# Top-k of a sparse attention layer: the two lists step by step beside one another, and the orders of all engines set anew

**Profiler page.** One profiled execution on the slowest core, in us unless ns is written; L12 is line 12 of the kernel. 1 busy time (PEld: TensorE's weight loads), 2 busy tenths in 40 slices (PEclk: granted clock), 3 DMA queues, 4 the chain that ended last, 5 costly groups with the idle time before them and its releaser, 6 DMA issues.

```text
span 1225.4 us, 16848 instructions; the slowest of 8 cores (1207.7 to 1225.4 us)
## 1 busy us (share of the span) xinstructions
PE 1139.3 (93%) x5832; PEld 526.7 (43%) x5832; DVE 637.2 (52%) x937; ACT 569.7 (46%) x561; POOL 253.6 (21%) x343
## 2 busy tenths in 40 slices
PE   6899999999799975899999899899999999999995
PEld 2554443345344433344445344344444444444442
DVE  3729989602789998546875324224335224443200
ACT  1348878634656856456889443502224112225000
POOL 0641011041544445111221443000000000000000
PEclk9799999999989988799999999999999999999998
DMA  9798566634967868789854996565211672104730
GB/s 291 246 191 287 186 227 245 236 137 174 286 229 241 273 224 260 252 249 301 277 173 129 294 296 179 168 137 144 98 69 36 144 184 85 69 35 83 163 99 34
DMA packets 104051, 227.63 MB, mean 186 GB/s; under 512 B 55840, under 2 KB 55840, under 8 KB 91680
## 3 DMA queue, kind: packets, MB, share of 16 engines
q0 software_dynamic: 25120, 138.47, 35.6%
q1 hardware_dynamic: 70688, 72.36, 21.4%
q10 hardware_dynamic: 8160, 15.73, 3.9%
HBM read 188.83 MB, written 29.36 MB: 178 GB/s over the span
## 4 chain that ended last, share of the span: by engine, by line
PE 58%; DVE 21%; DMA 9%; issue 6%; ACT 2%; POOL 2%; SPq 1%; DVEq 0%; POOLq 0%; ACTq 0%
PE psA L916 15%; PE psA L928 15%; PE psA L957 9%; PE psC L957 9%; DVE t L1753 5%; PE psA L858 4%; DVE fh L1756 4%; DMA ut<-scr_tu 3%; PE psC L894 3%; DMA xs<-x 3%; DVE fl L1764 1%; DVE t L1767 1%; DVE t L1762 1%; DMA dt<-scr_td 1%; PE psA L794 1%
## 5 line engine op out<-in xcount | busy, mean ns | idle before, releaser
L916 PE MATMUL psA<-gt,qx 128*128 128x512 fp8e4 x1024 | 245.2, 383 | 11.3 <-DMA ut<-scr_tu 11.3
L928 PE MATMUL psA<-ut,qx 128*128 128x512 fp8e4 x1024 | 243.0, 380 | 0.5 <-DVE h L1877 0.5
L1327 ACT ACTIVATE sg<-psA,sclg 128x512 f32<-128x512 f32 x128 | 87.4, 684 | 303.6 <-PE psA L916 303.3
L1877 DVE SCALAR_TENSOR_TENSOR h<-psA,sclu,sg 128x512 f32<-128x512 f32 x128 | 95.8, 750 | 232.7 <-PE psA L928 198.7
L916 PEld LDWEIGHTS psA<-gt,qx 128*128 128x128 bf16 x1024 | 99.8, 98 | 131.9 <-issue 17.3
L928 PEld LDWEIGHTS psA<-ut,qx 128*128 128x128 bf16 x1024 | 100.3, 98 | 122.1 <-issue 3.4
L821 PE MATMUL psA<-xn_fm,qx 128*128 128x512 bf16 x512 | 116.3, 383 | 3.4 <-ACT S_sb L1234 2.3
L957 PE MATMUL psC<-dt,k_fm 128*128 128x512 fp8e4 x512 | 113.0, 382 | 5.9 <-DMA dt<-scr_td 5.9
L957 PE MATMUL psA<-dt,k_fm 128*128 128x512 fp8e4 x512 | 111.2, 379 | 0.0
L334 POOL TENSOR_SCALAR stg<-stg,wm,wnm 128x2048 f32<-128x2048 f32 x48 | 100.0, 2084 | 37.8 <-DMA stg<-wd_r 18.0
L1241 ACT ACTIVATE stg<-stg 128x2048 f32<-128x2048 f32 x48 | 91.3, 1903 | 1.5 <-DMA stg<-wg_r 1.1
(11 more groups left out here) (155 smaller groups left out, 1242.3 us busy)
## 6 DMA issues: line engine op xcount, KB each, us to landing
stg<-wg_r POOLq DMA_DIRECT2D x32, 1024.0 KB, 7.2
stg<-wu_r POOLq DMA_DIRECT2D x32, 1024.0 KB, 6.6
stg<-wd_r POOLq DMA_DIRECT2D x32, 1024.0 KB, 9.3
gt<-scr_tg SPq DMA_DIRECT2D x17, 512.0 KB, 6.5
ut<-scr_tu SPq DMA_DIRECT2D x17, 512.0 KB, 7.5
xs<-x SPq DMA_DIRECT2D x16, 512.0 KB, 6.1
x2r<-x SPq DMA_DIRECT2D x16, 512.0 KB, 6.6
scr_x<-x2r SPq DMA_DIRECT2D x16, 512.0 KB, 4.5
```

Source lines behind the costliest of these rows:

```text
L916: mm = e.matmul(psA[cc % 2][:, 0:512], qx[:, c, ic, :], gt[i][:, ic * 512:(ic + 1) * 512], start=(ic == 0), stop=(ic == NE - 1))
L928: mm = e.matmul(psA[cc % 2][:, 512:1024], qx[:, c, ic, :], ut[i][:, ic * 512:(ic + 1) * 512], start=(ic == 0), stop=(ic == NE - 1))
L1327: e.activation(out=sg[cc % 2][:], in_=psA[cc % 2][:, 0:512], func=AF.Silu, bias=0.0, scale=sclg[:, c:c + 1]).then_inc(a_sg, 1)
L1877: e.scalar_tensor_tensor(out=h[cc][:, oc * 512:(oc + 1) * 512], in0=psA[cc % 2][:, 512:1024], scalar=sclu[:, c:c + 1], in1=sg[cc % 2][:], ...
```

**Starting point.**

| what | before |
|---|---|
| time, median of 3 | 1221.95 us (1220.61 to 1222.34) |
| the profiled execution: its time | 1226.98 us |
| its span on the slowest core, core 0 | 1225.4 us |
| spans of the eight cores | 1207.7 to 1225.4 us |
| mean granted TensorE clock, core 0 | 0.975 |
| busy, core 0: TensorE, VectorE, ScalarE, GpSimd | 1139.3, 637.2, 569.7, 253.6 us |

**Reference program.**

```
q, k, v = lin(LN(x), Wq, bq), lin(LN(x), Wk, bk), lin(LN(x), Wv, bv)
scores  = q @ k.T / sqrt(1024)
attn    = softmax(scores, all but the 32 largest of a row set to -inf)
x       = x + lin(attn @ v, Wo, bo)
z       = act_quant(LN(x))
h       = silu(z @ wq(w_gate).T) * (z @ wq(w_up).T)
y       = x + act_quant(h) @ wq(w_down).T
act_quant(a): round(a * 127 / max|a|) * max|a| / 127, by row
wq(w):        clip(round(w / mean|w|), -1, 1) * mean|w|
```

**Modification.** The steps of `low8` go into `top8`, so that a step on `fh` stands between two on `fl`, and the reverse; `top8` runs three times, and the fourth maximum of `fh` stands in `threshold`. The smaller list's maxima lie in the same tile `t8`, so that one reduction over 17 elements, written straight to the float column that `mask` reads, takes the place of a reduction over 16, a maximum of two columns and a cast. The negated row maximum moves from `mask` into `threshold`. `N_LN2A` is 5 instead of 6: the second normalisation of tile 6 reads through a buffer that is free only after the last `x2_sum`, and moves from between the top-k of tiles 13 and 14 to the gate products of the first group. The last tile's y is scaled, added and stored in two halves, the first of which waits for the first half of its products only. The order of calls on all engines is set anew; on ScalarE `ternary_pass(31)` now stands ahead of the first SiLU, and the ternary passes of the last weight each stand some items earlier. The arithmetic per tile is otherwise the same.

The core of the diff (of the orders, the first tiles and the end of the top-k of tiles 8 to 15 on VectorE and three places of ScalarE are shown):

```diff
-N_LN2A = 6
+N_LN2A = 5
-    t8 = sbuf(big, "t8", [128, 48], BF16)
-    tm = sbuf(big, "tm", [128, 18], BF16)
+    t8 = sbuf(big, "t8", [128, 64], BF16)
...
             for c in range(NT):
-                e.wait_ge(v_y, c + 1)
-                e.dma_start(out=y_d[c * 128:(c + 1) * 128, :], in_=x2l[c % 2][:]
-                            ).then_inc(d_y[c % 2], 16)
+                for hf in range(2 if c == NT - 1 else 1):
+                    cols = slice(512 * hf, 512 * hf + 512) if c == NT - 1 else slice(0, E)
+                    e.wait_ge(v_y, c + 1 + hf)
+                    e.dma_start(out=y_d[c * 128:(c + 1) * 128, cols], in_=x2l[c % 2][:, cols]
+                                ).then_inc(d_y[c % 2], 16)
                 if c + 2 < NT:
                     x2_load(c + 2)
             e.wait_ge(d_y[0], 16 * 8)
-            e.wait_ge(d_y[1], 16 * 8)
+            e.wait_ge(d_y[1], 16 * 9)
...
@@ -958,6 +962,8 @@
                                           dt8[ic // 8][:, (ic % 8) * 1024 + oh * 512:
                                                        (ic % 8) * 1024 + (oh + 1) * 512],
                                           start=(ic == 0), stop=(ic == NI - 1))
+                        if c == NT - 1 and oh == 0:
+                            mm.then_inc(p_dn, 1)
                     mm.then_inc(p_dn, 1)
...
+            ternary_pass(31)
             silu(0, 0, 0)
-            ternary_pass(31)
+            abs_pass(32)
             silu(0, 0, 1)
             softmax(15)
             silu(0, 0, 2)
-            abs_pass(32)
             pt_out(15)
+            abs_pass(33)
             silu(0, 0, 3)
-            abs_pass(33)
...
             silu(0, 2, 2)
-            xq_out(7)
+            ln2_center(6)
             abs_pass(38)
             silu(0, 2, 3)
+            ln2_round(6)
             silu(0, 3, 0)
             abs_pass(39)
+            xq_out(6)
             silu(0, 3, 1)
+            ln2_center(7)
...
             silu(1, 5, 3)
             silu(1, 6, 0)
-            ternary_pass(45)
-            silu(1, 6, 1)
-            silu(1, 6, 2)
-            ternary_pass(46)
-            silu(1, 6, 3)
             ternary_pass(47)
+            for cc in range(1, 4):
+                silu(1, 6, cc)
             for cc in range(4):
                 silu(1, 7, cc)
...
@@ -1740,6 +1730,8 @@
             def fold(t):
+                if t:
+                    e.wait_ge(v_tk, 14 * t)
                 e.wait_ge(a_pa, PSA["s", t, 1] + 1)
                 e.tensor_tensor(out=fh[:], in0=S_sb[t % 3][:, 0:1024], in1=S_sb[t % 3][:, 1024:2048],
                                 op=ALU.max).then_inc(v_tk, 1)
@@ -1748,38 +1740,37 @@
             def top8(t, r):
-                n = 15 * t + 2 + 2 * r
+                n = 14 * t + (1, 5, 9)[r]
                 e.wait_ge(v_tk, n)
                 e.max(out=t8[:, r * 8:(r + 1) * 8], in_=fh[:]).then_inc(v_tk, 1)
-                if r < 3:
+                if r < 2:
+                    lo = t8[:, 48 + 8 * r:56 + 8 * r]
                     e.wait_ge(v_tk, n + 1)
-                    e.match_replace(out=fh[:], in_to_replace=t8[:, r * 8:(r + 1) * 8],
-                                    in_values=fh[:], imm_value=NEG_BIG).then_inc(v_tk, 1)
-
-            def low8(t):
-
-                n = 15 * t + 9
-                e.max(out=t8[:, 32:40], in_=fl[:]).then_inc(v_tk, 1)
-                e.wait_ge(v_tk, n + 1)
-                e.match_replace(out=fl[:], in_to_replace=t8[:, 32:40], in_values=fl[:],
+                    e.max(out=lo, in_=fl[:]).then_inc(v_tk, 1)
+                e.wait_ge(v_tk, (n + 2, n + 2, n + 1)[r])
+                e.match_replace(out=fh[:], in_to_replace=t8[:, r * 8:(r + 1) * 8], in_values=fh[:],
                                 imm_value=NEG_BIG).then_inc(v_tk, 1)
-                e.wait_ge(v_tk, n + 2)
-                e.max(out=t8[:, 40:48], in_=fl[:]).then_inc(v_tk, 1)
-                e.wait_ge(v_tk, n + 3)
-                e.tensor_tensor(out=tm[:, 0:16], in0=t8[:, 30:14:-1], in1=t8[:, 32:48], op=ALU.min
-                                ).then_inc(v_tk, 1)
-                e.wait_ge(v_tk, n + 4)
-                e.reduce_max(out=tm[:, 16:17], in_=tm[:, 0:16], axis=AX.X).then_inc(v_tk, 1)
-                e.wait_ge(v_tk, n + 5)
-                e.tensor_tensor(out=tm[:, 17:18], in0=tm[:, 16:17], in1=t8[:, 31:32], op=ALU.max
-                                ).then_inc(v_tk, 1)
-
-            def mask(t):
-                e.wait_ge(v_tk, 15 * t + 15)
+                if r == 0:
+                    e.wait_ge(v_tk, n + 3)
+                    e.match_replace(out=fl[:], in_to_replace=lo, in_values=fl[:], imm_value=NEG_BIG
+                                    ).then_inc(v_tk, 1)
+
+            def threshold(t):
+
+                n = 14 * t + 11
+                e.wait_ge(v_tk, n)
+                e.max(out=t8[:, 24:32], in_=fh[:]).then_inc(v_tk, 1)
                 e.tensor_scalar(out=negm[:, t:t + 1], in0=t8[:, 0:1], scalar1=-1.0, scalar2=None,
                                 op0=ALU.mult).then_inc(v_neg, 1)
-                e.tensor_copy(out=pbp[:, 9:10], in_=tm[:, 17:18]).then_inc(v_neg, 1)
-                e.wait_ge(v_neg, 2 * t + 2)
+                e.wait_ge(v_tk, n + 1)
+                e.tensor_tensor(out=t8[:, 32:48], in0=t8[:, 30:14:-1], in1=t8[:, 48:64], op=ALU.min
+                                ).then_inc(v_tk, 1)
+                e.wait_ge(v_tk, n + 2)
+                e.reduce_max(out=pbp[:, 9:10], in_=t8[:, 31:48], axis=AX.X).then_inc(v_tk, 1)
+
+            def mask(t):
+                e.wait_ge(v_tk, 14 * t + 14)
+                e.wait_ge(v_neg, t + 1)
                 if t >= 4:
                     e.wait_ge(p_t, PST["p", t - 4 if t <= 10 else t - 3, 1] + 1)
                 e.tensor_scalar(out=P_sb[p_slot(t)][:], in0=S_sb[t % 3][:], scalar1=pbp[:, 9:10],
@@ -1913,11 +1904,13 @@
                 e.tensor_scalar(out=scld[:, c:c + 1], in0=scld[:, c:c + 1], scalar1=wm[:, 2:3],
                                 scalar2=None, op0=ALU.mult).then_inc(v_sd, 1)
                 e.wait_ge(v_sd, c + 1)
-                e.wait_ge(p_dn, c + 1)
                 e.wait_ge(d_x2l[c % 2], 16 * (c // 2 + 1))
-                e.scalar_tensor_tensor(out=x2l[c % 2][:], in0=psD[cc][:],
-                                       scalar=scld[:, c:c + 1], in1=x2l[c % 2][:],
-                                       op0=ALU.mult, op1=ALU.add).then_inc(v_y, 1)
+                for hf in range(2 if c == NT - 1 else 1):
+                    e.wait_ge(p_dn, c + 1 + hf)
+                    cols = slice(512 * hf, 512 * hf + 512) if c == NT - 1 else slice(0, E)
+                    e.scalar_tensor_tensor(out=x2l[c % 2][:, cols], in0=psD[cc][:, cols],
+                                           scalar=scld[:, c:c + 1], in1=x2l[c % 2][:, cols],
+                                           op0=ALU.mult, op1=ALU.add).then_inc(v_y, 1)
...
@@ -1988,146 +1981,140 @@
             ln2_out(0)
             fold(8)
             top8(8, 0)
+            ln2_stats(1)
             top8(8, 1)
-            ln2_stats(1)
+            x2_sum(4)
             top8(8, 2)
-            top8(8, 3)
             ln2_scale(1)
-            x2_sum(4)
-            low8(8)
+            threshold(8)
             ln2_out(1)
             mask(8)
             fold(9)
             top8(9, 0)
+            ln2_stats(2)
             top8(9, 1)
             x2_sum(5)
             top8(9, 2)
-            ln2_stats(2)
-            top8(9, 3)
-            low8(9)
+            ln2_scale(2)
+            threshold(9)
+            mask(9)
             x2_sum(6)
-            mask(9)
-            ln2_scale(2)
             fold(10)
...
+            top8(13, 0)
             x2_sum(10)
-            fold(13)
-            ln2_out(5)
+            top8(13, 1)
+            top8(13, 2)
+            threshold(13)
+            mask(13)
+            x2_sum(11)
+            fold(14)
             for i in range(3):
-                top8(13, i)
-            ln2_stats(6)
-            top8(13, 3)
-            low8(13)
-            x2_sum(11)
-            mask(13)
-            ln2_scale(6)
-            fold(14)
-            top8(14, 0)
+                top8(14, i)
             x2_sum(12)
-            top8(14, 1)
-            ln2_out(6)
-            top8(14, 2)
-            top8(14, 3)
-            low8(14)
+            threshold(14)
             mask(14)
             fold(15)
             top8(15, 0)
             x2_sum(13)
-            for i in range(1, 4):
-                top8(15, i)
-            low8(15)
+            top8(15, 1)
+            top8(15, 2)
+            threshold(15)
+            mask(15)
+            gate_times_up(0, 0, 0)
+            gate_times_up(0, 0, 1)
             x2_sum(14)
-            mask(15)
+            gate_times_up(0, 0, 2)
+            x2_sum(15)
+            gate_times_up(0, 0, 3)
             for cc in range(4):
-                gate_times_up(0, 0, cc)
-            x2_sum(15)
-            for cc in range(3):
```

(166 more changed lines are left out.)

323 lines of the change are left out of this document (160 added, 163 removed).

**Effect.** The kernel now needs 1.6% less time.

The kernel takes 1202.14 us in the median instead of 1222.12 (six runs each); the ratio is 0.984, with a 95% interval of 0.9826 to 0.9854, so 1.6% or about 20 us came off. Each median holds one execution in a slower state (1241.92 us before; 1224.65 us after, with a lower granted clock on one die), and the ratio compares the others alone.

What follows compares the result with a forecast made beforehand. TensorE was taken to bound most of the kernel, VectorE the top-k of the last eight tiles; 11 us there, 3 us from the down weights' wait and 1 us from the tail made 15 us: 1207 us, range 1198 to 1219.

Steps and rivals of the forecast that it cites:

- the discount on VectorE's list: Top-k of the last eight tiles: VectorE through some 16 us earlier, only 11 us reaching the end because weight staging must keep step.
- the price of the wait for the down weights: First down projection: ternary passes moved forward remove most of TensorE's 5.9 us wait for its weights, 3 us.
- 1.4 us per tile from the steps, 11 us in eight tiles: VectorE's top-k: six broken dependences 1.1 us, with lost maximum and cast 1.4 us per tile, 11 us over eight tiles.
- 4 us for the normalisation of tile 6, 1.5 us for the residual sum put behind the last mask: VectorE's top-k stretch: tile 6's normalisation leaves it, 4 us, and one residual sum goes behind the last mask, 1.5 us.
- The first eight tiles' saving is worth nothing: First eight tiles: their top-k hides behind full TensorE work, so what VectorE saves there is worth nothing.
- 1 us from the halved last output: Tail of the kernel: halving the last output shortens it by about 1 us.
- The way to the other side, staging at its old pace, 1226 us: ScalarE's list: staging keeps its pace, no gain arrives, moved normalisation (4 us) holds up gate products; 1226 us, slower chance 0.09.

**Why the prediction was right, and where it was not.**

The prediction was 1207 us, with 1198 to 1219 as its range; measured were 1202.14. Its direction, its place (VectorE's list from the top-k of tile 8 on) and the prices of what leaves that list were right or near; its reason why they reach the end was not. That the time came out near is in part luck: the discount on VectorE's list was too large, the price of the wait for the down weights too high, and the condition on which the list's gain depends, the other engines' orders, had no term at all.

The main cause of the measured outcome: from the fold of tile 8 to the last mask, the stretch, VectorE needs 170.9 us instead of 192.6, and the end of the kernel follows almost one to one (the last mask comes 21.9 us earlier, the span ends 20.8 earlier, medians of the cores). Of the 21.7 us, 17.8 are VectorE's own list (its steps without waits and hold-ups), 2.8 are waits for other engines and 1.1 are hold-ups: the time that steps beside GpSimd's clips take beyond the shortest of their kind. The shorter list arrives whole because the orders of all engines were set anew with it: the same top-k steps in the old orders shorten the own list by 13.4 us, but raise waits and hold-ups by 13.7, so that the stretch stays as long as it was and the kernel gains 3.9 us (ratio 0.9968); the new orders with the old steps gain 2.2 us (ratio 0.9982). With the clips of GpSimd cut from 2048 to 256 columns, the same steps in the old orders are worth 11.6 us: there the hold-ups are gone (0.3 us), and 8.3 of the 13.4 us arrive in the stretch; waits take the rest. The change as a whole still has 8.4 us of hold-ups, which is what is left to win in that stretch beside the list itself.

Point by point:

- **1.4 us per tile from the steps, 11 us in eight tiles.** Right in kind, somewhat small: with nothing else on VectorE a tile's top-k went from 17.88 to 16.15 us, 1.73 less, 1.21 of it from dependences broken and 0.52 from small steps lost. In the stretch the own list fell by 13.4 us.
- **4 us for the normalisation of tile 6, 1.5 us for the residual sum put behind the last mask.** Right for what leaves the stretch: 3.3 and 1.5 us less of such steps. That the move costs nothing behind it was not right: moved alone, right in front of tile 7's, it made the kernel 0.3% slower (ratio 1.0004 to 1.0057), as the part from the first gate product to the first down projection took 5.4 us more. In the whole change, where gate products stand between the two, that part takes 2.7 us more.
- **VectorE is through 16 us earlier, and 11 of them arrive, since the weights' staging must keep step.** This is the step that failed. VectorE's last mask came 21.9 us earlier, and all but a microsecond arrived: staging kept step at a DMA share of 0.85 where it had been 0.80. The discount was taken for the wrong reason and on the wrong quantity. What could take the gain away was the other engines' lists and GpSimd's clips, and with the new steps alone they took all of it in the stretch (13.7 us of waits and hold-ups against 13.4 us of list); the prediction counted the list of VectorE and gave the orders no price.
- **The first eight tiles' saving is worth nothing.** Nearly right, and for the whole change it looks exactly right: the fold of tile 8 starts at 317.7 us before and 317.1 after, though the eight tiles before it are 1.7 us shorter each. But in the traces of four pairs of kernels that differ by the new steps of the top-k, that fold starts 2.6 to 4.9 us earlier with them; in the whole change the new orders hide this, since with the old steps they let it start 3.2 us later. So some 3 of about 14 us got through, an estimate from one execution each in which the cores differ by 4 to 8 us. By its trace, what the kernel gained from the new steps alone came from here, since its stretch was no shorter.
- **3 us from the wait for the down weights.** Mis-sized. The 5.9 us were those of the slowest core alone; the eight cores waited 5.9, 1.5, 0, 1.4, 0.2, 1.3, 0.4 and 0.8 us in that execution. The wait is all but gone after, but the median of it was 1 us, and the stage in front of it, from the first gate product on, took 2.7 us more (253.8 to 256.5, median of the cores).
- **1 us from the halved last output.** Right: 12.9 us from the last product's start to the end became 11.7.
- **The way to the other side, staging at its old pace, 1226 us.** It didn't come. A slower kernel was near all the same, by another way: the new steps and VectorE's new order with the other engines' old ones took 1236.14 us. VectorE then waited 27.9 us in the stretch, most of it for tiles that ScalarE had not yet centred, which took the gain of the list; the loss arose behind the last mask, where the first gate product came 7.7 us later than before and the first down projection 15.5 us later.

Left open is which other engine's order gives most of the rest. The lists of ScalarE, TensorE and GpSimd presume one another (a list of one that comes late in one place stands still behind another), and their orders weren't tried one by one. That orders and steps need one another is shown; which order does it is not.

**What to carry to other kernels.**

Where every engine works off a fixed list, price a shorter list of the bound engine in two parts: what leaves its own list, which traces give well, and what it then meets, waits for the others and steps held up by a neighbour. The second can eat the first whole until the other lists are set to the new pace, so steps and orders have to be judged together. Read a point of time, too, from pairs of kernels: two effects of one change can cancel there. And take a wait from all cores before it enters a sum: one core's 5.9 us was 1 us in the median.

**What the runs showed of the hardware.**

A GpSimd operation stopped some VectorE steps for about as long as it lasted. In the kernel before, the 16-element minimum takes 0.17 us with no clip beside it, and up to 3.45 us beside clips; on core 0, in each of the five cases in which it takes longer, it ends 0.02 to 0.03 us behind the end of a clip:

```profile
332.87 3.45 DVE L1769 TENSOR_TENSOR tm<-t 128x16 bf16<-128x16 bf16 x1
```

```profile
332.24 4.06 POOL L334 TENSOR_SCALAR stg<-stg,wm,wnm 128x2048 f32<-128x2048 f32 x2
```

With the new top-k alone, the mask's addition (two inputs; 5.74 us instead of 1.23 beside two clips), the mask itself, the normalised output (2.86 instead of 0.68 beside one clip of 2.04 us) and the fold were held up in this way. In all ten kernels every step of the stretch with over 0.25 us of excess stood beside a GpSimd operation, and the maxima and replacements, with one input of bf16, were not held up once. With the clips cut to 256 columns the excess fell from 9.5 us to zero.

The Trainium skill, page "SBUF — State Buffer", section "Who interferes with whom", says that a VectorE instruction with two SBUF inputs, or in a two-port mode, shares a port pair with GpSimd, and that whoever issues first has it for the whole instruction while the other blocks. The ends of these steps, beside those of the clips, agree. The mask's addition that had already run some 0.6 us when the two clips began (338.26 against 338.86 us), and yet ended 1.08 us after them, agrees less well: by the records it was not left to finish first. Spans on GpSimd are rough in the profile, so this isn't settled.

A VectorE step that needs the one before it started 0.10 us after that one's end, one that doesn't 0.08 us before it, and in the tiles of pure top-k the difference makes 1.21 us per tile. The Trainium skill, page "VectorE: DVE Perf Modes", section "Rules for kernel authors", advises to minimise the count of chained operations, not semaphores; here ten steps of about 1.2 us in another order, no fewer than before, were worth more (1.21 us per tile) than the two small ones dropped and the reduction written in place (0.52 us).
